# Routed experts in 36 tiles instead of 39, some of them shared by two experts, with the router's work placed earlier

## The edit

The rows of an expert are now cut into pairs of tiles, whole tiles and half tiles of 64 rows. A slot may hold two half tiles of different experts, in its upper and lower 64 rows, which brings the slots to 36: nine pairs (18 slots), 7 whole tiles and 11 mixed ones. In a mixed tile each matmul becomes two, one for each half with the weights of its expert (parts); the second expert's w1 and w3 are loaded into wb by DMA, and its w2 is copied by ScalarE (second_w2). Ten tiles run first (four whole, three mixed, three whole), then eight rounds of a pair and a mixed tile, then the last pair. A mixed slot is added to the output in two halves, one after the other; the two adds of a pair are issued together. Pair buffers (xgT2, hT2, wb) are single, output buffers (yo) four. In the router part the logits come after two and a half parts of s_up rather than four, the transposes of the logits half a part later, and the rank matmuls ahead of s_up(1, 1) and s_down(0, 0); the chain on VectorE has some more steps and goes ahead of s_prod(0, 3) and s_prod(1, 0).

```diff
+HALF_T = P // 2
+SLOTS = ((2 * B * S + NE * (HALF_T - 1)) // HALF_T + 1) // 2
 DOUBLES = (2 * B * S - NE * (2 * P - 1) + 2 * P - 1) // (2 * P)
 ONE = 2 * DOUBLES
 LEFT = SLOTS - ONE
+WHOLE = (2 * B * S - NE * (P - 1) + P - 1) // P - ONE
+ROUNDS = DOUBLES - 1
+MIXED0 = LEFT - WHOLE - ROUNDS
+EARLY = 4
+LEAD = WHOLE + MIXED0
 RW = D + 4
...
+        w2b = [cut(late, 3072 * p + 2048, [FC, D]) for p in range(2)]
+        sil2 = [cut(work, 1024 + 256 * f, [2 * P]) for f in range(FC)]
+        hT2 = cut(late, 6144, [FC, 2 * P])
...
+        yo = [cut(masks, 1600 + 256 * p, [D]) for p in range(4)]
...
+            def load_second(s):
+                if s < EARLY + 2:
+                    sp.wait_ge(q["s_h"], 2 * FC * NG)
+                else:
+                    sp.wait_ge(q["e_h"], 2 * s - 2)
+                e = sp.value_load(sei[HALF_T:HALF_T + 1, bass.ds(slot_of(s), 1)], min_val=0, max_val=NE - 1)
+                up_weights(e, wb[s % 2], f"h_ld{s % 2}")
...
+            def accumulate(index, rows):
+                pool.indirect_dma_start(out[:, :], bass.IndirectOffsetOnAxis(ap=index, axis=0),
+                                        rows, None, compute_op=ALU.add).then_inc(q["e_add"], 16)
...
+            def halves(buf, done):
+                accumulate(to[buf][0:HALF_T, 0:1], yo[buf][0:HALF_T, :])
+                pool.wait_ge(q["e_add"], done + 16)
+                accumulate(to2[buf][:, 0:1], yo[buf][HALF_T:P, :])
+            for n in range(LEAD):
+                pool.wait_ge(q["e_yc"], n + 1)
+                after(pool, q["e_add"], adds(n))
+                if is_mixed(n):
+                    halves(n % 4, adds(n))
+                else:
+                    accumulate(to[n % 4][:, 0:1], yo[n % 4])
+            for j in range(DOUBLES):
+                pool.wait_ge(q["e_add"], adds(LEAD) + 64 * j)
+                for u in range(2):
+                    pool.wait_ge(q["d_yc"], 2 * j + u + 1)
+                    pool.wait_ge(q["d_to"], 2 * j + u + 1)
+                    accumulate(to[2 + u][:, 0:1], yo[2 + u])
+                if j < ROUNDS:
+                    pool.wait_ge(q["e_yc"], LEAD + j + 1)
+                    pool.wait_ge(q["e_add"], adds(LEAD) + 64 * j + 32)
+                    halves(j % 2, adds(LEAD) + 64 * j + 32)
...
             router_xt(2, 6)
-            s_up(0, 2)
+            s_up(0, 2, (0,))
             pe.wait_ge(q["r_ev"], 2 * NG - 2)
             router_xt(3, 6)
-            s_up(0, 3)
+            s_up(0, 2, (1,))
             logits()
+            s_up(0, 3, (0,))
+            logit_rows()
+            s_up(0, 3, (1,))
             s_up(1, 0)
-            logit_rows()
-            s_up(1, 1)
-            pe.wait_ge(q["ld_sh2"], 16)
-            s_down(0, 0)
             pe.wait_ge(q["r_mask"], 1)
             rhs = msk[:].rearrange("p t e -> p (t e)")
@@ -1005,6 +1063,9 @@
                 last = mm(ps[:, 7, t * NE:(T + 1) * NE], ones_bf[:], rhs[:, 0:(T + 1 - t) * NE], False, True,
                           skip_group_check=True)
             last.then_inc(q["r_rank"], 1)
+            s_up(1, 1)
+            pe.wait_ge(q["ld_sh2"], 16)
+            s_down(0, 0)
             s_up(1, 2)
...
+            def parts(o, left, m, first_w, second_w, k, n):
+                for h, w in enumerate((first_w, second_w)):
+                    last = mm(o[HALF_T * h:HALF_T * h + HALF_T, :], left[:, m, HALF_T * h:HALF_T * h + HALF_T], w,
+                              k == 0, k == n - 1)
+                return last
             def e_up(i, k, lagging=None):
                 s = 2 * i + k
-                p = k % 2
+                p = s % 2
                 pe.wait_ge(q["e_xt"], s + 1)
-                if isinstance(s, int) and s < 2:
-                    pe.wait_ge(q["d_hh"], 4 * DOUBLES - 2 + 2 * s)
-                else:
-                    pe.wait_ge(q["e_hh"], s - 1)
-                e = expert_of(s + ONE)
+                after(pe, q["e_hh"], s - 1)
+                if is_mixed(s):
+                    pe.wait_ge(q[f"h_ld{p}"], 32 * ((s - EARLY) // 2 + 1))
+                e = expert_of(slot_of(s))
                 for w in range(2):
+                    o = ps[:, 2 * p + w, :]
                     for m in range(KD):
-                        last = mm(ps[:, 2 * p + w, :], xgT[p][:, m, :],
-                                  w13[:, bass.ds(e, 1), w, m, :].rearrange("p a n -> p (a n)"), m == 0, m == KD - 1)
+                        own = w13[:, bass.ds(e, 1), w, m, :].rearrange("p a n -> p (a n)")
+                        if is_mixed(s):
+                            last = parts(o, xgT[p], m, own, wb[p][:, w, m, :], m, KD)
+                        else:
+                            last = mm(o, xgT[p][:, m, :], own, m == 0, m == KD - 1)
                     last.then_inc(q["e_h"], 1)
                     if w == 0 and lagging is not None:
-                        lagging = expert_of(lagging + ONE)
+                        lagging = expert_of(slot_of(lagging))
                 return lagging
...
+            def pair_up(j, slots):
+                pe.wait_ge(q["d_xt"], j + 1)
+                pe.wait_ge(q["d_lw"], 32 * j + 32)
+                for f in range(FC):
+                    if isinstance(j, int) and j == 0:
+                        pe.wait_ge(q["e_hh"], LEAD - 1 + f // 2)
+                    elif f < 2:
+                        pe.wait_ge(q["e_hh"], LEAD + j)
+                    else:
+                        pe.wait_ge(q["d_yc"], 2 * j + f - 3)
+                    for w in range(2):
+                        for m in range(KD):
+                            last = mm(ps[:, f, 2 * P * w:2 * P * w + 2 * P], wb[0][:, w, m, P * f:P * f + P],
+                                      xgT2[0][:, :, m, :], m == 0, m == KD - 1)
+                    last.then_inc(q["d_h"], 1)
+                    if f == 0:
+                        experts = [expert_of(n) for n in slots]
+                return experts
+            def pair_down(j, e):
+                pe.wait_ge(q["d_hh"], 4 * j + 4)
+                for u in range(2):
+                    for f in range(FC):
+                        last = mm(ps[:, 2 + u, 0:D], hT2[:, f, P * u:P * u + P],
+                                  w2s[:, bass.ds(e, 1), f, :].rearrange("p a n -> p (a n)"), f == 0, f == FC - 1)
+                    last.then_inc(q["d_y"], 1)
...
+            def mixed_up(j, e):
+                pe.wait_ge(q["e_xt"], LEAD + j + 1)
+                pe.wait_ge(q["h_ld1"], 64 + 32 * j)
+                for w in range(2):
+                    pe.wait_ge(q["d_hh"], 4 * j + w + 1)
+                    for m in range(KD):
+                        own = w13[:, bass.ds(e, 1), w, m, :].rearrange("p a n -> p (a n)")
+                        last = parts(ps[:, w, :], xgT[0], m, own, wb[1][:, w, m, :], m, KD)
+                    last.then_inc(q["e_h"], 1)
...
+            def mixed_down(j, e):
+                pe.wait_ge(q["e_hTa"], LEAD + j + 1)
+                pe.wait_ge(q["e_hTv"], LEAD + j + 1)
+                pe.wait_ge(q["h_w2"], MIXED0 + 1 + j)
+                pe.wait_ge(q["e_yc"], LEAD + j)
+                for f in range(FC):
+                    own = w2s[:, bass.ds(e, 1), f, :].rearrange("p a n -> p (a n)")
+                    last = parts(ps[:, 7, 0:D], hT[0], f, own, w2b[0][:, f, :], f, FC)
+                last.then_inc(q["e_y"], 1)
+            def round_(j, more=True):
+                e2, e1 = pair_up(j, (2 * j, ONE + WHOLE + j))
+                mixed_up(j, e1)
+                pair_down(j, e2)
+                mixed_hidden_t(j)
+                if more:
+                    mixed_trans(j + 1)
+                pair_trans(j + 1)
+                mixed_down(j, e1)
...
+            e8, e2, e1, e9 = pair_up(0, (slot_of(LEAD - 2), 0, ONE + WHOLE, slot_of(LEAD - 1)))
+            e_hidden_t(0, LEAD - 1)
+            e_down(LEAD - 2, e8)
+            mixed_up(0, e1)
+            e_down(LEAD - 1, e9)
+            pair_down(0, e2)
+            mixed_hidden_t(0)
+            mixed_trans(1)
+            pair_trans(1)
+            mixed_down(0, e1)
+            with pe.Fori(1, ROUNDS - 1) as j:
+                round_(j)
+            round_(ROUNDS - 1, more=False)
+            e, = pair_up(ROUNDS, (2 * ROUNDS,))
+            pair_down(ROUNDS, e)
...
+            def second_w2(buf, slot):
+                e = act.value_load(sei[HALF_T:HALF_T + 1, bass.ds(slot, 1)], min_val=0, max_val=NE - 1)
+                copy(w2b[buf].rearrange("p f d -> p (f d)"),
+                     w2s[:, bass.ds(e, 1), :, :].rearrange("p a f d -> p (a f d)")).then_inc(q["h_w2"], 1)
...
             s_prod(0, 2)
-            s_prod(0, 3)
             logits_in()
             one_hot(oh[0], lg, m1)
             v.tensor_tensor(esc[:], lg[:], spread(m1[:], 2, full), ALU.subtract).then_inc(q["r_esc"], 1)
@@ -2015,13 +2161,14 @@
                                        lg[:].rearrange(flat), ALU.mult, ALU.add))
             one_hot(oh[1], lg2, m2)
```

(219 more changed lines are left out.)

309 lines of the change are left out of this document (128 added, 181 removed).

## The computation

```python
logits = xf @ w_router
scores = jax.nn.softmax(logits, axis=-1)
expert_weights, expert_indices = jax.lax.top_k(scores, TOP_K)
cw = cw.at[jnp.arange(T)[:, None], expert_indices].add(expert_weights)
h = jax.nn.silu(jnp.einsum('td,edh->teh', xf, w1)) * jnp.einsum('td,edh->teh', xf, w3)
y = jnp.einsum('teh,ehd->ted', h, w2)
moe_out = jnp.einsum('te,ted->td', cw, y)
shared = jax.nn.silu(xf @ ws1) * (xf @ ws3) @ ws2
out = shared / (TOP_K + 1) + moe_out * (TOP_K / (TOP_K + 1))
```

## The kernel as it stood

| what | value |
|---|---|
| median of three runs | 744.26 us |
| profiled execution, its span | 743.15 us, 741.3 us |
| PE busy | 704.1 us, 95% |
| DVE, ACT, POOL busy | 52%, 38%, 18% |
| granted clock, 490 to 500 us | 0.58 |
| granted clock, 500 to 595 us and 595 to 735 us | 1.00 and 0.98 |
| POOL issue of one output add (39 of them) | 1.56 us |
| PE busy, 735 to 742 us | 0 |

### Its profile

The page is one execution under the profiler, slowest core; times in us unless marked ns, Lnnn a source line. Parts: engine busy times, 40 slices in busy tenths (PEclk is TensorE's granted clock), DMA queues, the critical chain, the costliest instruction groups (busy, mean ns, idle before and its releaser), DMA issues.

```text
span 741.3 us, 11374 instructions
## 1 busy us (share of the span) xinstructions
PE 704.1 (95%) x3506; PEld 499.7 (67%) x3507; DVE 384.4 (52%) x942; ACT 279.7 (38%) x595; POOL 130.2 (18%) x142
## 2 busy tenths in 40 slices
PE   9899999999899998999999999969999999999991
PEld 8767777777644334989997466548888866666660
DVE  4688877888326347887776282112333323333330
ACT  3544444444455465757775220101112112222220
POOL 3100000000000003200001016620232332322232
PEclk9999999999999999999999999979999999999997
DMA  9680000000070000029002004254655432232321
GB/s 301 183 257 13 1 0 0 0 0 0 1 228 0 1 8 0 3 78 374 2 0 87 0 16 143 88 171 142 164 148 128 94 43 44 43 49 44 50 30 21
DMA packets 50065, 54.76 MB, mean 74 GB/s; under 512 B 11198, under 2 KB 38672, under 8 KB 50030
## 3 DMA queue, kind: packets, MB, share of 16 engines
q1 hardware_dynamic: 42686, 44.57, 19.1%
q0 software_dynamic: 7344, 9.75, 8.0%
HBM read 37.35 MB, written 16.79 MB: 73 GB/s over the span
## 4 chain that ended last, share of the span: by engine, by line
PE 82%; DMA 7%; DVE 5%; issue 2%; ACT 2%; POOL 1%; SPq 0%; POOLq 0%; DVEq 0%; ACTq 0%
PE ps L505 72%; PE ps L508 11%; DMA expert_rows<-middle,row_index 6%; DVE stats L1542 1%; DMA early<-in_wk 1%; ACT work L1166 1%; DMA out_rows<-work,out_index 1%; POOL expert_rows L477 0%; DVE x_rows L1800 0%; DVE work L1827 0%; ACT work L1236 0%; DMA work<-expert_rows 0%; DVE x_rows L1836 0%; POOL out_rows L489 0%; DVE work L1695 0%
## 5 line engine op out<-in xcount | busy, mean ns | idle before, releaser
L505 PE MATMUL ps<-middle,work 128*128 128x256 f32 (+3 forms) x824 | 215.3, 411 | 2.4 <-ACT work L1166 1.2
L505 PEld LDWEIGHTS ps<-middle,work 128*128 128x128 f32 x824 | 151.4, 190 | 48.3 <-issue 28.4
L1166 ACT ACTIVATE work<-ps 128x512 f32<-128x512 f32 (+3 forms) x215 | 85.4, 435 | 222.0 <-PE ps L508 208.2
L508 PE MATMUL ps<-consts_sb,work 128*128 128x128 f32 x582 | 84.2, 279 | 12.0 <-DMA work<-expert_rows 7.3
L508 PEld LDWEIGHTS ps<-consts_sb,work 128*128 128x128 f32 x582 | 68.5, 142 | 37.1 <-issue 25.7
L505 PE MATMUL ps<-work,late 128*128 128x256 f32 (+1 forms) x416 | 82.0, 350 | 1.2 <-ACT work L1166 1.2
L505 PE MATMUL ps<-late,work 32*128 32x154 f32 (+3 forms) x704 | 80.6, 308 | 0.6 <-ACT work L1166 0.6
L505 PE MATMUL ps<-early,late 128*128 128x512 f32 (+2 forms) x192 | 77.6, 608 | 0.3 <-ACT early L1305 0.3
L448 POOL TENSOR_TENSOR rstd<-var_eps,minus_half 128x8 f32<-128x8 f32 (+1 forms) x10 | 13.9, 1392 | 364.6 <-DVE var_eps L1557 364.6
L505 PEld LDWEIGHTS ps<-work,late 128*128 128x128 f32 x416 | 70.1, 190 | 10.3 <-ACT work L1166 1.7
L505 PE MATMUL ps<-early,work 128*128 x168 | 76.0, 595 | 0.8 <-ACT work L1166 0.8
(11 more groups left out here) (200 smaller groups left out, 665.2 us busy)
## 6 DMA issues: line engine op xcount, KB each, us to landing
late<-in_w SPq DMA_DIRECT2D x18, 512.0 KB, 4.0
early<-in_w SPq DMA_DIRECT2D x16, 512.0 KB, 10.9
expert_rows<-work SPq DMA_DIRECT2D x39, 130.0 KB, 3.1
work<-expert_rows SPq DMA_DIRECT2D x39, 130.0 KB, 2.1
middle<-in_w SPq DMA_DIRECT2D x8, 512.0 KB, 8.1
out_rows<-x_rows SPq DMA_DIRECT2D x4, 512.0 KB, 3.3
x_rows<-in_x SPq DMA_DIRECT2D x2, 768.0 KB, 11.3
late<-in_ws SPq DMA_DIRECT2D x3, 512.0 KB, 3.9
```

Source lines behind the costliest of these rows:

```text
L505: return nc.tensor.matmul(o, l, r, start=start, stop=stop, **kw)
L508: return nc.tensor.transpose(o, i, ident[0:rows, 0:rows])
L1166: return nc.scalar.activation(o, i, ACT.Copy)
```

## On the chip

Run time went down by 2.8%.

The changed kernel takes 724.15 us, the median of four runs (721.24 to 726.58), beside 744.17 us for the kernel before (743.95 to 747.43). The ratio is 0.972, with a 95% interval of 0.968 to 0.976: faster by 20 us. The profiled execution took 724.1 us, its span is 722.3 us. Runs of one kernel differ by up to 7 us (732.22 to 739.41 with the routing alone), so the experiments that ran once are read by their rounds and their tail rather than by the whole time.

The account below looks back on a forecast made before the run. TensorE was taken to set the pace: -17.5 us for three tiles, +4.5 for mixed tiles, -8 for routing, -4.5 for the end and +3.5 for the rounds sum to -22 us, giving 722 us, 80% range 713 to 734.

Parts of the forecast that it names:

- Three tiles fewer, if halves overlap: Expert tiles on TensorE: three single tiles removed from the path, -17.5 us, if a mixed tile costs PE what a single does.
- the strongest other side: Mixed tiles: halves with separate weights don't overlap, up to 5.2 us more each, 57 us, about 775 us; chance of slower 0.07.
- The price of the halves: Mixed tiles on TensorE: two half records cost 0.54 us against 0.46 for a full one; 0.4 us per tile, +4.5 us.
- The routing: Router part: sooner logits, transposes and rank matmuls remove nearly all of PE's 7.3 us wait and 2 us of low clock, -8 us.
- The step that missed: Rounds of pair and mixed tile: hand-overs with fewer buffers, and POOL's adds close to the round's 16.7 us, +3.5 us.
- The end: Last two adds: each 1.6 us of issue and 3.78 us of landing, issued together instead of one after the other, -4.5 us.

## Review

### Why the prediction was right

It said 722 us, 713 to 734, and 724.15 was measured. The gain of 20 us has two main causes, and each was run by itself. With the routing alone placed sooner the kernel before took 734.9 us instead of 742.8, because TensorE's wait of 7.3 us for the first expert rows fell to 0.7 us and the granted clock behind it was 1.00 where it had been 0.50. With the tiles and the end changed but the routing left in its old order it took 733.2 us, because three tiles fewer go through TensorE and the last adds end sooner. That makes 7.9 and 9.5 us; the 2.6 us that are left come only with both.

**Three tiles fewer, if halves overlap.** I charged 17.5 us for three tiles, which is 5.84 us each, as measured over 17 tiles (5.9, as I had it for one, would have given 17.7). I said that this stands on halves of 64 columns running side by side, as two halves cost 0.54 us of PE against 0.46 us for one whole record before. They do. Each half's records are of the form 128*64, 64 columns. The records of rows 3 stand in fours in the trace before (two matmuls, one for ps rows 0 to 63 and one for 64 to 127):

```profile
281.57 1.08 PE L505 MATMUL ps<-early,late 128*64 128x512 f32 x4 [0.34 <-ACT early L1305]
```

One after another the four would have taken 4 x 0.46 = 1.84 us, an estimate from the 0.46 us of a whole record. In the trace after, the records of the two experts start 0.01 us apart and the next ones 0.43 us later, as whole records do. With both halves put on the same 64 rows of ps sixteen records took 7.01 us instead of 3.58 and the kernel 778.0 us, which is the slow outcome of 775 us that I had named as the strongest other side.

**The price of the halves.** I charged 0.4 us for each mixed tile. With whole matmuls in their place the expert stage was 5.2 us shorter, 0.47 us for each of 11. It lies not in the half matmuls but at the changes between them and whole ones. In one round, after and with whole matmuls, the mixed tile's down takes 1.88 and 1.83 us, the pair's up 7.10 and 6.90, the mixed up 3.58 and 3.44, the pair's down 3.56 and 3.45; the pair's matmuls are the same in both and still took 0.31 us more. Inside each group the records start at the same distance in both kernels, 0.43 us in the mixed up and 0.21 to 0.22 us in the others. Only at a change is it longer: 0.31 us where it is 0.22, or 0.52 where it is 0.43, and the record behind the change then follows 0.05 to 0.10 us later than usual. That makes 0.14 to 0.20 us for each of three changes of a round; the fourth follows the idle gap behind the transposes and costs nothing that the trace shows. With both halves on the same rows of ps the distances at the changes are the same, 0.31, 0.31 and 0.52 us, so it is not the overlap that costs.

**The routing.** I said that nearly all of a wait of 7.3 us would go, and with it 2 us of low clock, and booked 8 us. The wait fell to 1.4 us. The expert rows came 5.9 us sooner against the attention stage, 4.7 us of it up to the row index. The new slots made the steps on VectorE from the rank matmuls to the row index 6.8 us long instead of 5.1, which will have kept part of the wait; without them, with the routing alone, it fell to 0.7 us. My reading of the clock was off: 0.58 was the mean of ten microseconds of which 3.2 were idle and 1.7 at 1.00, and TensorE ran at 0.50 for about 5 us. After, it stayed at 1.00, and that was worth 2.5 us: the same first transposes and matmuls took 16.96 us before and 14.45 us with the routing alone. The sum is 8.4 us.

**The step that missed.** I booked 3.5 us for the rounds and named two reasons, fewer buffers and a chain of adds close to the round's length, some 16 us. The adds were not close. The second half add goes out 10.6 us after the first pair add (643.71 to 654.27). With some 3.3 us for its landing, an estimate from the distance of two half adds, the chain is 13.9 us long in a round of 17.7. GpSimd idles 5.7 us behind the last issue, and what ends that is VectorE's result of the next pair. The two half adds are 3.3 to 3.6 us apart, where I had some 4.5.

What costs is the hand-over: even with whole matmuls a round took 17.24 us where a pair and a single tile before took 16.64. TensorE is idle for 0.3 to 0.4 us once a round, ahead of the mixed tile's down, which needs hidden rows that were transposed just before. From the start of the last transpose to the first matmul behind it are 0.54 to 0.71 us in the six rounds, where it was 0.11 us between the single tiles before: there the down of a tile ran one tile later and met no wait. The down starts 0.45 to 0.48 us behind the end of VectorE's copy of the transposed rows in the six rounds that the program loops over, and 0.20 us behind it in the first and the last round, which are written out. So some 0.25 us of a looped round come with the loop; why was not tried. The hand-over is 0.6 x 8 = 4.8 us over eight rounds; that is somewhat too much, as the first round has only 0.30 us behind its last transpose. The spans leave another 1.2 us that were not in the sum at all. At the start of the experts TensorE waits 0.82 us for a copy and 0.85 us for expert rows whose load took 4.9 us; that these are the 1.2 us was not tried.

**The end.** I booked 4.5 us, and the tail was 5.85 us shorter, but in three parts of which I had named one. With the last two adds put in turn again it was 2.8 us longer, so I had overrated that part: the 3.78 us that I took for the landing begin with the issue, so the 1.6 us of issue are inside them, and the second add still has to be issued behind the first, 1.88 us after it. Another 1.4 us is the first of the two adds, which goes out 1.4 us behind TensorE's last record in the chain instead of 2.9, as before GpSimd still waited 2.2 us for the add ahead of it. From the end of the last add's issue to the end of the span it was 8.8 us before and 7.1 us after. In the change the last wait for the adds also went from GpSimd to the sync engine; whether that is the 1.7 us was not tried. That the term came near its size is luck.

Together: -17.5 + 5.2 + 4.8 + 1.2 for the tiles, -8.4 for the routing, -5.9 for the end, which is -20.6 us; the spans differ by 19.0 us, with the 1.6 us of the attention stage. The rounds cost 2.5 us more than booked, and the end and the routing brought 1.8 us more, which is part of why the time came so near.

### What to carry to other kernels

When groups of rows are padded to 128, half tiles of two groups can share a TensorE pass at nearly the price of one tile (0.47 us more on 5.84 here), if the two halves write different 64 rows of ps (on the same rows sixteen records took 7.01 us instead of 3.58) and their matmuls stand close together in the code (with eight records of one half ahead of the other a down took 2.78 us instead of 1.88); keep the changes between half and whole matmuls few, at 0.14 to 0.20 us each here. Price an idle stretch of TensorE by its own length and by the clock behind it: behind 7.3 us of idling the granted clock was 0.50 for 5 us, at a cost of 2.5 us, behind 7.1 us with the routing back it was 0.50 for 4 us, and behind waits of 1.4 and 0.7 us it was 1.00. Where a loop hands over between two kinds of tile, look for a result that is used right after it is made: here it cost up to 0.6 us a round. In the kernel before the order left it one tile of time, and the first matmul stood 0.11 us behind the last transpose; that order was not tried in the new rounds.

### What was not expected of the hardware

The two halves did not have to come in strict turn. With two matmuls (four records) of the upper half ahead of two of the lower one, all of them still ran side by side, their records 0.01 to 0.06 us apart and the sixteen in 3.63 us where they had taken 3.58. With four matmuls (eight records) ahead, the lower half began after four records, 0.91 us late, and the group took 2.78 us instead of 1.88; the kernel took 735.0 us instead of 724.2.

A half add of 64 rows was hardly cheaper to issue than one of 128: 1.42 against 1.57 us of GpSimd.
